# Other unread matmuls in the first attention, semaphores cleared inside later blocks, and the expert gates ahead of the mixing

## Chip, cores and metric

The kernel runs on all 8 cores of one Trainium2 chip. Two cores share one of the four batch entries: both compute attention for its 1024 tokens, and in the last feed-forward each takes one half of them. The metric is the device time in microseconds of the slowest core; the time of a kernel is the median of its runs.

## What is computed

```python
x = x + attn_a(layernorm(x))   # 16 heads of 8, bias log(exp(-|pos_i - pos_j|) + 1e-8), 1024 tokens
x = x + ffn(layernorm(x))      # expert-mixed weights, below
x = x + attn_b(layernorm(x))   # 16 heads of 64, causal, alibi, 2 null keys, l2-normed q and k
x = x + ffn(layernorm(x))
...
h = relu(x @ gate_w1.T + gate_b1)
g = (h @ gate_w2.T + gate_b2).mean(over tokens)        # 8 gates for the batch entry
mW1, mb1 = W1 + sum_e g_e TW1_e, b1 + g @ Tb1
mW2, mb2 = W2 + sum_e g_e TW2_e, b2 + g @ Tb2
out = gelu(x @ mW1.T + mb1) @ mW2.T + mb2
```

## The kernel before

The program is a sequence of blocks. A block holds one instruction queue for each engine, written out by hand, with waits on semaphores between them; a block ends when all its engines have ended. In order they are: `project_a` (layernorm, q, k and v of the first attention), `attend_a` (the first attention), `ffn` with `project=True` (output projection, gates, feed-forward, and the norms for the next attention), one block for the whole second attention, and `ffn` with `project=False`. After `project_a`, after `attend_a` and after the first `ffn` stands a block more, made by `restart`, in which SyncE clears the semaphores that the block before used.

`project_a` splits q and k into three bf16 parts, writes them to DRAM and reads them back in another layout (`aa_q`, `aa_k`), partly from ScalarE's queue. TensorE's last work in it is the sum of squares of the null keys (`psT`, line 279).

`attend_a` works on 8 pairs of heads in 128 steps g. For a step TensorE makes two score matmuls (line 1072), 51 rows by 512 columns, ScalarE takes the exponential of each (line 979), and four steps later TensorE multiplies them with the values (line 1136), in fp32 over 128 rows. The maxima that the exponential subtracts are computed ahead: for each use u two bf16 matmuls of 48 rows (line 1080) fill one of two buffers `psM`, and VectorE reduces it (line 993). Eight uses make a group; its maxima go over GpSimd's splitting, a turning on TensorE (line 1104), a copy on ScalarE and a small DMA into rows of `aa_q`, and the scores of the group wait for that DMA. TensorE does the first 14 uses (`LEAD`) before the first step, and from then on each step g also holds use g + 14.

Between these TensorE has matmuls whose result nobody reads. In the kernel before they are `keep_busy` (line 1096), bf16, with 48 rows and 512 columns: two behind each use of the lead from the sixth on (`SPARE_FROM`, `SPARE_EACH`), six behind the lead (`SPARE`), two in each of the steps 1 to 3, and four and eight around the turning of the last output. In `ffn` they are `unread` (line 637), fp32 with 128 rows and 256 columns, on the identity.

In `ffn` TensorE turns the sorted output into token order (line 611), projects it (620), turns the normalised x (627) and computes the gate layer (632). `expert_gates` (647) gives what VectorE needs for `mixer` (437); `mix` (670) adds the weighted expert weights to the base weights, in two halves for each of the two weights. `gates` (652, 653) gives g in two layouts from `hwide` (430), for the biases and for `second_bias` (659, 660). `up` (682) feeds ScalarE's gelu (582), `down` (689) multiplies with the second weights, and VectorE adds the result to x (471) and, in the first `ffn`, takes the statistics for the next norm. Each half of the tokens has four `up` and four `down`. SyncE issues there the DMAs of the expert weights `tw1` and `tw2` (2 MB each) and of four weights of the second attention.

Of the kernel before, what the change touches and what calls it, by code (L numbers as in the profile page):

```python
# [49 lines left out]


A_RUNS = [(5, 1), (3, 2), (0, 3)]

PROJECT_SEMS = ("x_loaded0 x_loaded1 w_loaded scaled var_ready std_ready xn_ready xn_turned xnT_copied qk_ready "
                "v_ready v_copied v_zeroed pos_loaded part1 rest_ready part2 part3q part3k step null_landed null_sq null_summed null_rooted stored0 "
# [14 lines left out]
def project_a(nc, t, d):  # L70


    with ExitStack() as c:
# [180 lines left out]
        @block.tensor  # L254
        def _(pe):
            m = nc.tensor

            def turn_xn(j):
                pe.wait_ge(s["xn_ready"], j + 1)
                for i in range(j * H, (j + 1) * H):  # L260
                    ins = m.transpose(psT[:, i * P:(i + 1) * P], xn[:, i, :], t["identf"][:])
                ins.then_inc(s["xn_turned"], 1)

            pe.wait_ge(s["w_loaded"], 32)
            turn_xn(0)
            turn_xn(1)
            pe.wait_ge(s["scaled"], 1)
            for j in range(2):
                pe.wait_ge(s["xnT_copied"], j + 1)
                for i in range(2):  # L270
                    m.matmul(psQK[i][:, cols(j)], wqkv[:, i * D:i * D + D], xnT[:, cols(j)], start=True, stop=True)\
                     .then_inc(s["qk_ready"], 1)
            for i in range(NT):
                ins = m.matmul(psV[:, i * P:(i + 1) * P], xnT[:, i * P:(i + 1) * P], wqkv[:, 2 * D:3 * D],
                               start=True, stop=True)
            ins.then_inc(s["v_ready"], 1)
            pe.wait_ge(s["null_sq"], 1)

            m.matmul(psT[:, 0:HB * NNULL], halves[:], sq[:].rearrange("p h n -> p (h n)"), start=True, stop=True)\
             .then_inc(s["null_summed"], 1)  # L280


class Steps:
# [34 lines left out]
def ffn(nc, t, d, to, name, project):  # L318
# [3 lines left out]
    with ExitStack() as c:  # L322
# [64 lines left out]
        with nc.Block() as block:  # L387
# [214 lines left out]
            def _(pe):  # L602
# [113 lines left out]
                        unread(2)  # L716
                unread(1)
                expert_gates()
                pe.wait_ge(s["mix_ready"], 1)
                mix(0, 0)  # L720
                gates()
                mix(0, 1)
                second_bias()
                if not project:
# [7 lines left out]
                if project:  # L732
                    up(1, 0)
                    up(1, 1)
                    pe.wait_ge(s["mw2_ready"], 2)
                    for i in range(H):
                        down(0, i)
                        if i % 2:
                            up(1, 2 + i // 2)
                else:  # L740
                    pe.wait_ge(s["gelu"], FB - 1)
                    unread(1)
                    pe.wait_ge(s["mw2_ready"], 2)
# [13 lines left out]
            @block.sync  # L757
            def _(sp):
                if project:
                    for n in ("tw1", "tw2"):  # L760
                        sp.dma_start(t[n][:], d[n]).then_inc(s[n + "_loaded"], 16)
                    for n in BIG:
                        sp.dma_start(t[n], d[n]).then_inc(s["also_loaded"], 16)
                    sp.wait_ge(s["also_loaded"], 16 * len(B_WEIGHTS))
                if to is not None:
                    out = to[0].rearrange("(t p) e -> p t e", p=P)
                    for j in range(2):

                        sp.wait_ge(s["x_done"], j + 1)
                        sp.dma_start(out[:, j * H // 2:(j + 1) * H // 2], piece(j)[0]).then_inc(s["stored"], 16)  # L770
                    sp.wait_ge(s["stored"], 32)


def attend_a(nc, t, d):
# [17 lines left out]
    RING = 8  # L792
    SPLIT = 9
    NULLS_AT = 7
    SPARE = 6
    SPARE_FROM = 5
    SPARE_EACH = 2

    def events(g):

# [31 lines left out]
    with ExitStack() as c:  # L832
# [217 lines left out]
        def _(pe):  # L1050
# [42 lines left out]
            def keep_busy(out, h, count=1):  # L1093

                for _ in range(count):
                    mm.matmul(out, head(q, qk_rows[h], h, 0, P), head(k, qk_rows[h], h, 0, 512), start=True, stop=True)

            def turn_max(G):

                n = taken["turn", G]  # L1100
                pe.wait_ge(m_split, 5 * G + 5)
                if G > 0:
                    pe.wait_ge(exp_done, n - 2)
                mm.transpose(psS[n % 3][:, 0:P // 2].bitcast(BF16), mparts[:], t["identb"][:]).then_inc(s_ready, 1)
# [34 lines left out]
                ins.then_inc(pv_done, 1)  # L1139

            pe.wait_ge(consts, 16 * A_CONSTS)
            for u in range(LEAD):
                free_for(u)
                max_score(u, 0)
                max_score(u, 1).then_inc(use_ready, 1)
                if u == FIRST_TURN:
                    turn_max(0)
                if u >= SPARE_FROM:
                    keep_busy(psS[2][:], 1, SPARE_EACH)
            keep_busy(psS[2][:], 1, SPARE)  # L1150
            last = number["out", NPAIR - 1]
            for g in range(TOTAL):
                u = g + LEAD
                for h in range(2):
                    score(g, h)
                    if u < TOTAL:
                        if h == 0:
                            free_for(u)
                        ins = max_score(u, 1 - h)
                        if h:  # L1160
                            ins.then_inc(use_ready, 1)
                    elif u >= TOTAL + 2:
                        if h == 0 and u == TOTAL + 2:
                            pe.wait_ge(use_done, last - 1)
                        keep_busy(psM[last % 2][:, (1 - h) * 512:(2 - h) * 512], 1 - h)
                if g >= LAG and (g < STEPS or g % STEPS != LAG):
                    if g >= STEPS and g % STEPS == LAG + 1:
                        values(g - LAG - 1)
                    values(g - LAG)
                elif g < LAG and g > 0:  # L1170
                    keep_busy(psO[:], 0, SPARE_EACH)
                if turn_behind(g) is not None:
                    turn_max(turn_behind(g))
                for kind, which in events(g):
                    if kind == "out":
                        turn_out(which)
            for g in range(TOTAL - LAG, TOTAL):
                values(g)
            pe.wait_ge(exp_done, len(scored))
            keep_busy(psS[0][:], 0, 4)  # L1180
            turn_out(NPAIR - 1)
            keep_busy(psS[0][:], 0, 8)

# [235 lines left out]
def project_b(nc, block, t, d, hf, last_out):  # L1421
# [18 lines left out]
    @block.sync  # L1440
    def _(sp):
        if last:

            sp.wait_ge(last["o_ready"], 2 * HALF)

        if hf == 0:
            sp.dma_start(t["qb"][DB:B_M, :, :], d["b_qrows"].unsqueeze(1).broadcast_to([B_M - DB, HALF, L]))\
              .then_inc(s["rows"], 16)
        rows = d["b_krows"][hf]
        sp.dma_start(t["kb"][DB:B_ROWS, :, :], rows).then_inc(s["rows"], 16)  # L1450
        sp.dma_start(t["kc"][DB:B_M, :, :], rows[0:B_M - DB]).then_inc(s["rows"], 16)

        def double(i):

            cols = slice(i * 2 * P, (i + 1) * 2 * P)
            sp.wait_ge(s["k_lo_moved"], 16 * i + 16)
            sp.dma_start(t["ka"][DB:P, :, cols], t["ka"][0:DB, :, cols]).then_inc(s["k_hi_doubled"], 16)

        for i in range(NT // 2):

            cols = slice(i * 2 * P, (i + 1) * 2 * P)
            if i < NT // 2 - 1:
                sp.wait_ge(s["qa_done"], 2 * i + 2)
                sp.dma_start(t["qb"][0:DB, :, cols], t["qa"][0:DB, :, cols]).then_inc(s[f"rows{i}"], 16)
            if i > 0:
                double(i - 1)
            sp.wait_ge(s["ka_done"], 2 * i + 2)
            if i < NT // 2 - 1:
                sp.dma_start(t["kc"][0:DB, :, cols], t["ka"][0:DB, :, cols]).then_inc(s[f"rows{i}"], 16)
            sp.dma_start(t["kb"][0:DB, :, cols], t["ka"][DB:P, :, cols]).then_inc(s["k_lo_moved"], 16)  # L1470
        double(NT // 2 - 1)
# [551 lines left out]
        out.add(dve, 1)  # L2023


def restart(nc, *sems):

    numbers = sorted(s.num for group in sems for s in group.values())

    starts = [n for n in numbers if n - 1 not in numbers]  # L2030
    ends = [n + 1 for n in numbers if n + 1 not in numbers]
    with nc.Block() as block:
        @block.sync
        def _(sp):
            for start, end in zip(starts, ends):
                sp.sem_clear(range(start, end))


def attention_b(nc, t, d):

    with ExitStack() as c:
# [41 lines left out]
def hybrid_layer(nc, d):  # L2083
    def sb(c, n, s, dt): return c.enter_context(nc.sbuf_tensor(n, s, dt))
    half = {"identh": F16, "upper": BF16, "lower": BF16}
    with ExitStack() as whole:
# [15 lines left out]
        with ExitStack() as first:  # L2102
# [3 lines left out]
            with ExitStack() as c:  # L2106
# [12 lines left out]
                with ExitStack() as p:  # L2119
                    t["sems_p"] = {n: p.enter_context(nc.semaphore("pa_" + n)) for n in PROJECT_SEMS}  # L2120
                    project_a(nc, t, d)
                    restart(nc, t["sems_p"])
                attend_a(nc, t, d)
                restart(nc, t["sems_a"])
            with ExitStack() as c:
                t["tw1"], t["tw2"] = (sb(c, n, [P, NE, FF], F32) for n in ("tw1", "tw2"))
                ffn(nc, t, d, None, "f1", True)
            restart(nc, t["sems_f"])
        with ExitStack() as last:
            t["qa"], t["ka"] = (sb(last, "tb_" + n, [P, HALF, L], F16) for n in ("qa", "ka"))  # L2130

# [162 lines left out]
```

## Time and profile before

| | us |
|---|---|
| median of 3 runs | 601.59 |
| the three runs | 602.84, 591.78, 601.59 |
| the profiled execution, its own time | 597.62 |
| its span on the slowest core (core 3) | 595.8 |
| TensorE matmul busy | 547.1 (92%) |
| VectorE busy | 440.9 (74%) |
| ScalarE busy | 415.5 (70%) |

All times of rows are counted from the start of the span. The time of the profiled execution lies 1.8 us above the span. PE is TensorE, PEld its weight loads, DVE VectorE, ACT ScalarE, POOL GpSimd, SP SyncE; a q behind the name means the sequencer of the engine. PEclk is the clock that TensorE was granted, as a share of 2.4 GHz. An fp32 matmul leaves two records, so x8 is four matmuls; some records can be missing. The duration of a merged row ends with its last record, and neighbouring rows overlap where matmuls are pipelined.

### The profile page before, as it was taken

To read this page: it belongs to the slowest core of one execution; us is meant where nothing else is said; L and a number is where in the kernel's file an instruction comes from. 1 tells how busy PE (TensorE), PEld (TensorE's weight loads), DVE (VectorE), ACT (ScalarE), POOL (GpSimd) and SP (SyncE) were. 2 spreads that over 40 slices of the span, in tenths; PEclk is the share of its full clock that TensorE was granted. 3 is DMA by queue.
4 is the path that set the end of the run, shared out by engine and by line. 5 is a ranking of instruction groups with operands and counts; after the bars stand their busy time and mean duration, and the time that the engine had idled before them with its cause. 6 is when DMAs were issued, how large, how long until landed. Compare 5 with 4: busy or idle time off the path is not lost. (4 is left out here: it accounts for less than half of the span.)

```text
span 595.8 us, 16580 instructions; the slowest of 8 cores (587.6 to 595.8 us)
## 1 busy us (share of the span) xinstructions
PE 547.1 (92%) x6585; PEld 348.0 (58%) x6585; DVE 440.9 (74%) x787; ACT 415.5 (70%) x821; POOL 279.5 (47%) x387
## 2 busy tenths in 40 slices
PE   4299999999999998999889999999979999999987
PEld 2133233333333345574447889998438788989864
DVE  4696999999998014259886888885997689987361
ACT  3506988998899813447664777888778298899742
POOL 5124556755674420108634555553773265666230
PEclk9655999999999989998786888888899799999999
DMA  4420201111201057013350000000245000000430
GB/s 122 141 52 23 59 21 53 54 53 43 64 3 43 3 147 277 2 32 66 93 133 21 3 3 3 3 4 7 59 100 131 20 4 4 3 4 4 152 133 18
DMA packets 30300, 32.16 MB, mean 54 GB/s; under 512 B 7309, under 2 KB 24983, under 8 KB 29599
## 3 DMA queue, kind: packets, MB, share of 16 engines
q1 hardware_dynamic: 30057, 30.91, 18.5%
q8 instruction: 53, 0.87, 0.6%
q10 hardware_dynamic: 168, 0.20, 0.1%
q14 instruction: 22, 0.18, 0.1%
HBM read 21.73 MB, written 1.84 MB: 40 GB/s over the span
## 5 line engine op out<-in xcount | busy, mean ns | idle before, releaser
L979 ACT ACTIVATE aa_prob<-aa_psS 128x512 f32<-128x512 f32 x256 | 139.0, 596 | 26.7 <-PE aa_psS L1072 23.9
L993 DVE TENSOR_REDUCE aa_mx<-aa_psM 128x2 f32<-128x1024 f32 x128 | 148.9, 1219 | 9.7 <-PE aa_psM L1080 9.1
L1837 ACT ACTIVATE tb_hi<-b_psS 128x512 f16<-128x512 f32 x144 | 87.1, 605 | 37.2 <-PE b_psS L1731 31.8
L1889 POOL TENSOR_TENSOR tb_lo<-tb_full,tb_hi 128x512 f16<-128x512 f32 x64 | 73.9, 1157 | 78.3 <-ACT tb_full L1837 77.9
L1380 DVE TENSOR_REDUCE tb_nm<-b_psM 128x1 f32<-128x512 f32 (+7 forms) x128 | 92.6, 753 | 16.0 <-PE b_psM L1357 13.7
L1730 PE MATMUL b_psS<-tb_qa,tb_ka 128*128 128x128 f16 x576 | 93.5, 230 | 1.4 <-DMA tb_qb<-tb_turned 0.4
L1731 PE MATMUL b_psS<-tb_qb,tb_kb 94*128 94x128 f16 x576 | 93.6, 231 | 0.0
L1080 PE MATMUL aa_psM<-aa_k,aa_q 48*128 48x512 bf16 x256 | 82.4, 420 | 11.6 <-DMA aa_k<-parts 9.1
L1072 PE MATMUL aa_psS<-aa_q,aa_k 51*128 51x512 bf16 x256 | 83.7, 396 | 4.3 <-ACT aa_prob L979 3.6
L1837 ACT ACTIVATE tb_full<-b_psS 128x512 f32<-128x512 f32 x144 | 87.0, 604 | 0.0
L1765 PE MATMUL b_psO<-tb_v,tb_hi 128*128 128x65 f16 x576 | 70.0, 199 | 0.9 <-POOL tb_lo L1889 0.9
L1910 DVE TENSOR_TENSOR tb_lo<-tb_full,tb_hi 128x512 f16<-128x512 f32 x80 | 56.1, 701 | 18.4 <-ACT tb_full L1837 17.0
L1767 PE MATMUL b_psO<-tb_v,tb_lo 128*128 128x65 f16 x576 | 69.7, 198 | 0.0
L1766 PE MATMUL b_psO<-tb_v,tb_hi 128*128 128x64 f16 x576 | 69.6, 197 | 0.0
L927 POOL TENSOR_TENSOR aa_prob<-aa_prob,aa_near 128x256 f32<-128x256 f32 x64 | 46.4, 730 | 41.1 <-ACT aa_prob L979 41.1
L1730 PEld LDWEIGHTS b_psS<-tb_qa,tb_ka 128*128 128x128 f16 x576 | 58.1, 103 | 3.3 <-ACT tb_full L1837 1.8
L1765 PEld LDWEIGHTS b_psO<-tb_v,tb_hi 128*128 128x128 f16 x576 | 56.9, 101 | 5.1 <-issue 1.1
L1731 PEld LDWEIGHTS b_psS<-tb_qb,tb_kb 94*128 94x128 f16 x576 | 59.5, 103 | 0.3 <-issue 0.3
L1766 PEld LDWEIGHTS b_psO<-tb_v,tb_hi 128*128 128x128 f16 x576 | 56.2, 101 | 1.1 <-issue 0.4
L1355 PE MATMUL b_psM<-tb_kc,tb_qb 91*128 91x512 f16 x192 | 55.0, 362 | 1.9 <-DVE tb_null L1315 0.8
L1767 PEld LDWEIGHTS b_psO<-tb_v,tb_lo 128*128 128x128 f16 x576 | 55.9, 100 | 0.0
L1072 PEld LDWEIGHTS aa_psS<-aa_q,aa_k 51*128 51x128 bf16 x256 | 17.4, 95 | 44.2 <-ACT aa_prob L979 37.4
(263 smaller groups left out, 1100.8 us busy)
## 6 DMA issues: line engine op xcount, KB each, us to landing
tw<-in_tw_dram SPq DMA_DIRECT2D x2, 2048.0 KB, 12.7
perm<-in_perm_dram SPq DMA_DIRECT2D x8, 256.0 KB, 3.0
tb_kb<-tb_ka SPq DMA_DIRECT2D x8, 256.0 KB, 3.8
tb_ka<-tb_ka SPq DMA_DIRECT2D x8, 256.0 KB, 3.7
tb_qa<-in_tw_dram SPq DMA_DIRECT2D x1, 2048.0 KB, 9.9
tb_ka<-in_tw_dram SPq DMA_DIRECT2D x1, 2048.0 KB, 15.0
parts<-pa_parts SPq DMA_DIRECT2D x3, 512.0 KB, 3.0
tb_qb<-tb_qa SPq DMA_DIRECT2D x6, 256.0 KB, 3.1
```

The lines of the kernel that those rows point to most:

```text
L979: nc.scalar.activation(prob[:, g % RING, h, :], psS[n % 3][:], ACT.Exp).then_inc(exp_done, 1)
L993: v.tensor_reduce(mx[:, part, :, tile], buffer_of(("max", u))[:].rearrange("p (h q) -> p h q", h=2), AX.X, ALU.max, negate=True).then_inc( ...
L1072: mm.matmul(psS[n % 3][:], head(k, rows[h], i * 2 + h, kb * P, (kb + 1) * P), head(q, rows[h], i * 2 + h, half * 512, half * 512 + 512), s ...
L1080: return mm.matmul(buffer_of(("max", u))[:, h * 512:h * 512 + 512], head(q, qk_rows[h], p * 2 + h, qb * P, (qb + 1) * P), head(k, qk_rows[ ...
L1380: ins = v.tensor_reduce(nm[:, q:q + 1], M[:, col:col + (q + 1) * P], AX.X, ALU.max, negate=True)
L1730: m.matmul(out, row("ka", P, n, *keys), row("qa", P, n, *queries), start=True, stop=False)
L1731: ins = m.matmul(out, row("kb", B_ROWS, n, *keys), row("qb", B_ROWS, n, *queries), start=False, stop=(q != kb))
L1765: m.matmul(out, hi[:, r, cols], v1, start=False, stop=False, skip_group_check=True)
L1766: m.matmul(out[:, 0:DB], hi[:, r, cols], v2, start=False, stop=False, skip_group_check=True)
L1767: ins = m.matmul(out, lo[:, r, cols], v1, start=False, stop=(q == kb), skip_group_check=True)
L1837: a.activation(to[:, r, :], psS[(par + u) % 2][:], ACT.Exp).then_inc(s["exp_done"], 1)
L1889: p.tensor_tensor(lo[:, r, :], full[:, r, :], hi[:, r, :], ALU.subtract).then_inc(s["lo_pool"], 1)
```

## The change

It has four parts. In the first attention the unread bf16 matmuls of 48 rows are replaced by `fill`, fp32 matmuls of the identity with `aa_near` over all 128 rows; two of them (512 columns) come ahead of the first maximum, one of 384 columns behind every use of the lead, and eight of 512 columns stand at the end of `project_a`. `restart` has no block of its own any more: SyncE clears the semaphores of `project_a` and `attend_a` at the head of its queue in the first `ffn`, and those of `ffn` at the head of its queue in the second attention. In both `ffn` the gates come ahead of the first mixing. In the first `ffn` the last two `up` of the second half of the tokens come behind `down(0, 0)` and `down(0, 1)` instead of behind `down(0, 1)` and `down(0, 3)`.

```diff
+A_UNREAD = 8
@@ project_a, tensor, behind null_summed
+            for _ in range(A_UNREAD):
+                m.matmul(psT[:, 512:1024], t["identf"][:], xnT[:, 0:512], start=True, stop=True)
+
+def restart(sp, *sems):
+    numbers = sorted(s.num for group in sems for s in group.values())
+    starts = [n for n in numbers if n - 1 not in numbers]
+    ends = [n + 1 for n in numbers if n + 1 not in numbers]
+    for start, end in zip(starts, ends):
+        sp.sem_clear(range(start, end))
@@ ffn, tensor
                 expert_gates()
+                gates()
                 pe.wait_ge(s["mix_ready"], 1)
                 mix(0, 0)
-                gates()
                 mix(0, 1)
@@
                     for i in range(H):
                         down(0, i)
-                        if i % 2:
-                            up(1, 2 + i // 2)
+                        if i < 2:
+                            up(1, 2 + i)
@@ ffn, sync
                 if project:
+                    restart(sp, t["sems_p"], t["sems_a"])
@@ attend_a
-    SPARE = 6
-    SPARE_FROM = 5
-    SPARE_EACH = 2
+    FILL = 384
@@
+            def fill(out, cols, count=1):
+                for _ in range(count):
+                    mm.matmul(out[:, 0:cols], t["identf"][:], near[:].rearrange("p t e -> p (t e)")[:, 0:cols],
+                              start=True, stop=True)
@@
             pe.wait_ge(consts, 16 * A_CONSTS)
+            fill(psS[2], 512, 2)
             for u in range(LEAD):
                 free_for(u)
                 max_score(u, 0)
                 max_score(u, 1).then_inc(use_ready, 1)
                 if u == FIRST_TURN:
                     turn_max(0)
-                if u >= SPARE_FROM:
-                    keep_busy(psS[2][:], 1, SPARE_EACH)
-            keep_busy(psS[2][:], 1, SPARE)
+                fill(psS[2], FILL)
@@
                 elif g < LAG and g > 0:
-                    keep_busy(psO[:], 0, SPARE_EACH)
+                    fill(psO, 256)
@@
             pe.wait_ge(exp_done, len(scored))
-            keep_busy(psS[0][:], 0, 4)
+            fill(psS[0], 512)
             turn_out(NPAIR - 1)
-            keep_busy(psS[0][:], 0, 8)
+            fill(psS[0], 512, 2)
@@ project_b, sync
         if hf == 0:
+            restart(sp, t["sems_f"])
@@ the old restart, with a block of its own, and its three calls
-    with nc.Block() as block:
-        @block.sync
-        def _(sp):
-            for start, end in zip(starts, ends):
-                sp.sem_clear(range(start, end))
-                    restart(nc, t["sems_p"])
-                restart(nc, t["sems_a"])
-            restart(nc, t["sems_f"])
```

## Rows read from the trace of the kernel before

**Rows 1.** Cores: span and mean granted clock of each.

```profile
core 0: 589.7 us, clock 0.948
...
core 3: 595.8 us, clock 0.904
```

**Rows 2.** Stretches of core 3: length, PE busy (records), PEclk, DMA share, GB/s.

```profile
17.50:20.70 3.20, 0.01 (x1) 0.95 0.79 296
20.70:26.60 5.90, 0.00 (x0) 0.50 0.56 173
...
32.00:45.00 13.00, 12.85 (x41) 0.50 0.21 45
45.00:57.00 12.00, 12.00 (x60) 0.50 0.09 25
...
58.00:70.00 12.00, 12.00 (x137) 1.00 0.17 50
...
215.10:218.50 3.40, 3.40 (x9) 0.52 0.75 193
...
330.00:390.00 60.00, 60.00 (x1044) 0.81 0.01 3
```

**Rows 3.** Timeline of PE: start, duration, instruction, count [idle before, releaser].

```profile
13.70 1.02 PE L271 MATMUL pa_psq<-pa_xnT,pa_w 128*128 128x512 f32 x2
14.56 1.02 PE L271 MATMUL pa_psk<-pa_xnT,pa_w 128*128 128x512 f32 x2
...
17.20 0.31 PE L279 MATMUL pa_psT<-pa_nsq,pa_halves 128*128 128x32 f32 x2
26.62 1.03 PE L1080 MATMUL aa_psM<-aa_k,aa_q 48*128 48x512 bf16 x4 [9.11 <-DMA aa_k<-parts]
...
43.13 2.34 PE L1096 MATMUL aa_psS<-aa_k,aa_q 48*128 48x512 bf16 x5
44.85 0.60 PE L1072 MATMUL aa_psS<-aa_q,aa_k 51*128 51x512 bf16 x1
...
53.11 1.08 PE L1136 MATMUL aa_psO<-aa_prob,aa_vst 128*32 128x256 f32 x8
...
58.15 0.39 PE L1072 MATMUL aa_psS<-aa_q,aa_k 51*128 51x512 bf16 x1
...
59.26 0.39 PE L1072 MATMUL aa_psS<-aa_q,aa_k 51*128 51x512 bf16 x1
```

**Rows 4.** Timeline of DVE, 26 to 72.

```profile
27.27 9.15 DVE L993 TENSOR_REDUCE aa_mx<-aa_psM 128x2 f32<-128x1024 f32 x8 [1.16 <-PE aa_psM L1080]
...
62.35 0.17 DVE L1004 TENSOR_TENSOR aa_most<-aa_mx 128x8 f32<-128x8 f32 x1
```

**Rows 5.** Timeline at the first boundary, ACT.

```profile
25.92 1.28 ACT L952 ACT_TABLE_LOAD   x1 [0.61 <-PEq L2032]
```

**Rows 6.** Timeline at the last boundary, DVE.

```profile
571.54 0.87 DVE L399 BATCH_NORM_STATS2 norm_stats<-x 128x6 f32<-128x128 f32 x4 [0.32 <-PEq L2044]
```

**Rows 7.** Timeline of SP, first issue behind the first maxima's DMA.

```profile
41.17 0.75 SPq L67 DMA_DIRECT2D aa_q<-parts  x2
```

**Rows 8.** Timeline of core 3, PE, head of the first feed-forward.

```profile
215.10 6.07 PE L611 MATMUL f_psT<-perm,opart 128*128 128x512 f16 x20 [0.63 <-PEq L2032]
```

**Rows 9.** The same of core 5.

```profile
216.15 4.48 PE L611 MATMUL f_psT<-perm,opart 128*128 128x512 f16 x20 [0.63 <-PEq L2032]
```

**Rows 10.** Timeline of PE, first feed-forward of core 3.

```profile
234.81 1.07 PE L670 MATMUL f_psD<-tw,f_mixer 128*32 128x256 f32 x16 [0.46 <-DVE f_mixer L437]
235.81 0.39 PE L652 MATMUL f_psG<-gw,f_hwide 128*128 128x8 f32 x2
...
236.35 1.03 PE L670 MATMUL f_psD<-tw,f_mixer 128*32 128x256 f32 x13
...
251.68 3.84 PE L689 MATMUL f_psD<-f_mw,f_u 128*128 128x128 f32 x32 [0.78 <-ACT f_u L582]
```

**Rows 11.** Timeline of DVE, first feed-forward of core 3.

```profile
255.63 0.69 DVE L471 TENSOR_TENSOR x<-x,f_psD 128x512 f32<-128x512 f32 x1 [0.57 <-PE f_psD L689]
```

More of the change, by code:

```diff
@@ L2023, in _ @@
         out.add(dve, 1)
[L2026 to L2031, printed above, removed]
-    with nc.Block() as block:
-        @block.sync
-        def _(sp):
-            for start, end in zip(starts, ends):
-                sp.sem_clear(range(start, end))
 def attention_b(nc, t, d):
```

## The prediction, made before the changed kernel ran

> **What bounds the kernel now.** I read the cores first [rows 1]: core 3 is the slowest at 595.8 us with a mean granted clock of 0.904, core 0 needs 589.7 at 0.948. The stretches of core 3 [rows 2] say where: at 0.81 in the second attention (330 to 390), while the mean of core 0 leaves no room for so long a stretch at 0.81. That pair of cores sets the end, and six microseconds of the span hang on a state that the same program does not show on other cores.
>
> The same view shows the stretch that the change is about. From 20.7 to 57 us the granted clock is 0.50, that is 1.2 GHz, although from 32 to 57 TensorE is busy for 24.85 of 25 us [rows 2]. What it does there are 48-row bf16 matmuls: maxima (L1080) and `keep_busy` (L1096) [rows 3]. The first 128-row fp32 values come at 53.11, and in 58 to 70 the clock is 1.00. Before that it fell shortly ahead of 20.7 (mean 0.95 from 17.5 to 20.7, then 0.50 [rows 2]); the last matmul of the projection had ended at 17.5 (17.20 + 0.31 [rows 3]).
>
> Who is last in this stretch? VectorE's timeline [rows 4]: eight maxima in 9.15 us, 1.144 each back to back. The first starts at 27.27 and the 24th has ended at 62.35. That is 35.1 us for work that takes 3 x 9.15 + 0.17 = 27.6. So VectorE stood for 7.5 us, and it waited for TensorE: a turn of the lead from u = 5 on holds four matmuls of about 0.43 at half clock (five `keep_busy` in 2.34 [rows 3]), 1.7 us against 1.144. After 62 VectorE has its pace of (9.15 + 0.17) / 8 = 1.165 per step; TensorE's own is 58.15 to 59.26 = 1.11 at full clock [rows 3]. So what the lead loses is not made good later, and what it gains stays.
>
> **The change, part by part.** *Eight unread matmuls behind the null sums.* A 128-row fp32 matmul of 512 columns takes 0.86 at clock 1.00 (starts at 13.70 and 14.56 [rows 3]), 1.71 at half. Eight run from 17.5 to 24.4. Their cover: nothing of TensorE is due before the next block, and ScalarE holds the projection's block open until 25.92 - 0.61 = 25.31 [rows 5]. Cost nothing; if the clock were at half there, 13.7 us and the block would end at 31.2, 5.9 later.
>
> *The boundary.* With a restart block between, ScalarE waited 0.61 [rows 5]; the one boundary without, before the last feed-forward, cost VectorE 0.32 [rows 6]. So each removed block is worth 0.3 us. At the first boundary nothing of it is won for the maxima by itself, as TensorE waited there for a DMA of `aa_k` until 26.62 [rows 3]. But two 512-column fills are now queued ahead of the first maximum: 25.31 + 0.32 = 25.63, + 1.72 = 27.35, and VectorE begins at about 27.85 instead of 27.27: **-0.6**.
>
> *The lead.* A turn is two maxima (0.21 each) and a fill of 384 columns (0.64): 1.07 at full clock, under VectorE's 1.144. So VectorE sets the pace. The first score needs the maxima's DMA, which had landed by 41.17 [rows 7], 3.7 us before TensorE came to the score at 44.85 [rows 3]; now TensorE is there at 27.85 + 12 x 1.144 + 0.17 + 0.43 + 0.64 = 42.8, and the DMA, 0.6 later than before, at 41.8: still early. In steps 1 to 3 four bf16 matmuls and a 256-column fill take 1.28, 0.14 over VectorE's pace, 0.4 in all. I put all stalls at 0.5. The 24th maximum then ends at 27.85 + 27.6 + 0.5 = 55.95, against 62.35: **6.4 us**. Bounds: 3.4 if the clock falls once more (below), 7.0 if no stall and no late start of the lead comes.
>
> *Full rows at the end of the first attention.* There the old fills (L1096) ran, and on core 3 the clock stood at 0.52 from 215.1 to 218.5 [rows 2]. So twenty records of the turning of the output took 6.07 [rows 8]; on core 5 4.48 [rows 9]. The new ones take the same time (four times 0.21 against one of 0.86, eight against two) but over all rows. Gain between 0 and 1.6, as the wait ends in the chain projection, norm, gate. I take the upper end, **1.6**: the values, also fp32 over 128 rows, run up to 210.6, and the clock is 1.00 where they recur at 58 to 70 [rows 2].
>
> *Semaphores.* Two more boundaries lose their block: 2 x 0.3 = **0.6**. The clears now stand at the head of SyncE's queue, ahead of the DMAs of `tw1`, `tw2` and the four weights in the feed-forward and ahead of `qb`, `kb`, `kc` in the second attention. They wait for nothing; some tenths at most for DMAs that are needed much later (`tw1` at 234.8, issued near 215).
>
> *Gates ahead of the mixing, in both feed-forwards.* TensorE stands 0.46 before the mixing, for `mixer` [rows 10]. `hwide` is ready before `mixer`, so the gates run in that gap. They took 236.35 - 235.81 = 0.54 between the two mixings, which are on the path to `up`. Now 0.1 of them sticks out: 0.4 each, **0.8**. Bounds 0 (if something holds `up` that I don't see) and 1.1.
>
> *`up(1, 2)` and `up(1, 3)` earlier.* TensorE's wait of 0.78 for the last gelu goes [rows 10]. But `down(0, *)` ends one `up`, 0.86, later, and VectorE's first addition hangs on it. The chain behind was held by ScalarE's table load, which comes earlier, so only some 0.25 of the 0.86 reach it; VectorE stood 0.57 before its second addition at 255.63 [rows 11]. 0.57 - 0.25 = **0.3**. Bounds -0.3 and 0.6.
>
> Sum: 6.4 + 1.6 + 0.6 + 0.8 + 0.3 = **9.7 us**, 597.6 to 587.9 for the profiled execution. The four known times are 591.8, 597.6, 601.6, 602.8. Their spread is of the size that the 0.81 stretch makes (6 us between cores 0 and 3), so I take the time from the middle of the four, 599.7, and forecast **590**. The median shown, 601.6, less 9.7 would be 591.9.
>
> The page "TensorE: Matmul & The Clock Gate" of the Trainium skill (Part 1, the note on the peak-current limiter) states that three cores of a die in dense matmuls take the whole die to 13/16, and that it depends on the data. The trace agrees on the level (0.81) but not on the reach: cores 2 and 3 have it, core 0 of the same die does not. It speaks against a change that puts dense fp32 matmuls on all cores ahead of the first attention; third rival. The same page (Part 1, "What's actually happening") has the clock set by how busy the PE has been; by that alone the old fills would have served as well as the new ones, and rows 2 speak against it.
>
> **Rivals.** *First: the clock falls once more*, either in the pause from 24.4 to 25.6 (longer on cores whose ScalarE ends later) or in step 0, which has no fill. For: it fell after 17.5. Against: there TensorE had stood for about 3 us before the clock went down [rows 2]. Price: the two first fills 1.7 later and one or two turns at 2.13 instead of 1.144 until it rises, 3 us: gain 6.7, **593**.
>
> *Second: the 0.81 state stays away*, as it did on core 0. Nothing in the change does it; in numbers the fastest known time, 591.8, less 9.7: **582**.
>
> *Third, slower: the 0.81 state comes in the lead*, since all cores now run over full rows from 17.5 on. Place: each step of the first attention. TensorE's 1.11 becomes 1.11 / 0.81 = 1.37, over VectorE's 1.165: 0.2 x 128 = 26 us on top of the forecast: **616**. It decides from a clock of 1.11 / 1.165 = 0.95 downwards. Against: the fills multiply an identity, and the clock was 1.00 from 58 to 70.
>
> *Fourth: the change doesn't do what it says*, the fills don't hold the clock. Then a turn takes 0.85 + 1.28 = 2.13, the lead ends at 25.6 + 3.4 + 14 x 2.13 = 58.9 instead of 44.85, 14 us later, less the 3.3 of the other parts: **610**.
>
> **How the numbers follow.** Forecast 0.57, first rival 0.13, second 0.20, third 0.07, fourth 0.03. The forecast's own range is 585 to 595, by the bounds of the lead, of the turning and by the state. For 8 in 10: 581 (second rival) to 598 (first rival with 5 of state); beyond lie the slow ones. This kernel's measurement can tell about 2% from no change, that is 589.6. Faster by more: the second rival and some four tenths of the forecast, 0.20 + 0.24 = 0.44; slower 0.10; the rest 0.46.
>
> **What would show it.** The clock 1.00 from 14 to 214 in every core; the 24th maximum ended near 56; the first score near 43; the turning of the output in 4.5 on all cores; 0.32 at each boundary; no gap before the mixing. Wrong if the clock column shows 0.50 or 0.81 between 25 and 57, or if maxima in the lead start more than 1.2 apart.

## The result and the profile after

The changed kernel runs in 592.76 us, median of six runs (583.79 to 633.17), the kernel before in 601.48 on the same chip (591.23 to 602.84). The ratio is 0.9877, 95% interval 0.9849 to 0.9906: 1.2% faster, and by the 2% bound of this measurement no change. It is taken over the runs in which no pair of cores and no die stood at a lower clock (three such runs of the changed kernel, 584.2 in the mean, against 591.5), so 591.88, 593.64, 593.65 and 633.17 are not in it. The forecast was 590, in a range of 581 to 598. The same kernel timed again on another chip, in five rounds, gave 581.33 against 590.79, ratio 0.9831 [0.9818, 0.9845].

The cores of the profiled execution of after, which took 591.88 us (span and mean granted clock of TensorE; they answer to [rows 1]):

```profile
core 0: 590.1 us, clock 0.937
...
core 3: 577.7 us, clock 0.985
```

Core 1 needs 589.6, the others 576.3 to 580.6. A granted clock of 0.81 (the 0.81 state from here on) is there again, on another pair (cores 0 and 1; before: 2 and 3). A stretch of core 0 (length, TensorE busy and records, granted clock, DMA share, GB/s):

```profile
400.00:500.00 100.00, 96.23 (x1142) 0.80 0.18 44
```

It lasts some 160 us in both, from 269 to 429 before and from 403 to 564 after, and costs 7.5 us before and 11.4 after: the second attention of that pair takes 307.2 against 299.7, and 311.1 against 299.7. The slowest cores differ by 595.8 - 590.1 = 5.7 us; with these prices taken off, 588.3 and 578.7, by 9.6. The Trainium skill's page "TensorE: Matmul & The Clock Gate", Part 1 (the note on the peak-current limiter), has a whole die at 13/16 in such a state. The level agrees; the reach in these two profiles does not, while four profiles of another chip have it on a whole die (below).

The same view of core 3 of after:

```profile
17.50:24.50 7.00, 7.00 (x20) 1.00 0.75 249
24.50:25.50 1.00, 0.30 (x1) 1.00 0.39 94
27.50:32.00 4.50, 4.50 (x17) 1.00 0.30 71
48.00:56.00 8.00, 8.00 (x97) 1.00 0.20 59
212.00:240.00 28.00, 26.53 (x170) 1.00 0.59 205
```

The clock is 1.00 where [rows 2] have 0.50 from 20.7 to 57 and 0.52 at 215. TensorE's timeline of the same core (start, duration, instruction, count, idle before and releaser) shows what holds it:

```profile
17.69 7.11 PE L284 MATMUL pa_psT<-pa_xnT,identf 128*128 128x512 f32 x16
...
25.66 1.95 PE L1114 MATMUL aa_psS<-aa_near,identf 128*128 128x512 f32 x4 [0.85 <-PEq L75]
27.54 0.39 PE L1093 MATMUL aa_psM<-aa_k,aa_q 48*128 48x512 bf16 x2
27.86 0.91 PE L1114 MATMUL aa_psS<-aa_near,identf 128*128 128x384 f32 x2
28.71 0.39 PE L1093 MATMUL aa_psM<-aa_k,aa_q 48*128 48x512 bf16 x2
...
38.76 0.23 PE L1123 MATMUL aa_psS<-identb,aa_mparts 128*128 128x128 bf16 x1 [0.35 <-POOL aa_mparts L931]
...
44.28 0.39 PE L1085 MATMUL aa_psS<-aa_q,aa_k 51*128 51x512 bf16 x1
...
208.99 4.48 PE L625 MATMUL f_psT<-perm,opart 128*128 128x512 f16 x20 [0.30 <-PEq L845]
...
226.65 0.39 PE L666 MATMUL f_psG<-gw,f_hwide 128*128 128x8 f32 x2
...
227.11 1.97 PE L684 MATMUL f_psD<-tw,f_mixer 128*32 128x256 f32 x32
...
240.65 5.52 PE L703 MATMUL f_psD<-f_mw,f_u 128*128 128x128 f32 x48
...
255.26 1.10 PE L1435 MATMUL b_psM<-wb_big,xqT 128*128 128x512 f32 x2 [0.30 <-PEq L401]
```

VectorE's timeline, to be held against [rows 4]:

```profile
27.98 9.38 DVE L1006 TENSOR_REDUCE aa_mx<-aa_psM 128x2 f32<-128x1024 f32 x8 [2.16 <-PE aa_psM L1093]
...
56.68 0.17 DVE L1017 TENSOR_TENSOR aa_most<-aa_mx 128x8 f32<-128x8 f32 x1
```

The unread matmuls bridge the pause to 24.8, the two fills follow at 25.66. The first eight maxima take 9.38 instead of 9.15: they have TensorE's pace, 28.71 - 27.54 = 1.17. At 38.76 TensorE has stood 0.35 for GpSimd's splitting of the first maxima (`aa_mparts`). The turning of the output takes 4.48, not 6.07 [rows 8]; the gates run in the gap that [rows 10] show as 0.46, the mixing's 32 matmuls behind them; the last 48 `down` matmuls have no wait of 0.78 left among them.

By stage, median of the eight cores in one profiled execution each (the last row ends with VectorE's last addition):

| stage | before | after | difference |
|---|---|---|---|
| first maximum starts at | 27.36 | 27.81 | +0.45 |
| to the end of the 24th maximum | 35.22 | 28.71 | -6.5 |
| to the start of the first feed-forward | 152.69 | 152.30 | -0.39 |
| to `mixer` (core 5 before: 17.81) | 19.48 | 17.81 | -1.67 |
| to the first `up` | 3.48 | 2.88 | -0.60 |
| to VectorE's second addition | 17.68 | 17.34 | -0.34 |
| to the second attention | 8.84 | 8.28 | -0.56 |
| second attention | 299.70 | 299.76 | +0.06 |
| last feed-forward | 22.03 | 21.39 | -0.64 |

The second attention starts 9.4 us earlier in the mean (255.27 against 264.68), and 0.64 come behind it: 10.0.

### The profile page after: what moved, and what is told of

The parts are those of the page before. It is cut to its first block and busy times, and to the rows that moved or that the text cites. A ratio compares the mean times of both kernels' runs of the same rounds, so it can differ in the third digit from the quotient of the medians.

```text
span 590.1 us, 16581 instructions; the slowest of 8 cores (576.3 to 590.1 us)
## 1 busy us (share of the span) xinstructions
PE 550.4 (93%) x6603; PEld 353.4 (60%) x6603; DVE 440.3 (75%) x787; ACT 415.3 (70%) x821; POOL 280.8 (48%) x387
## 3 DMA queue, kind: packets, MB, share of 16 engines
q1 hardware_dynamic: 30057, 30.91, 19.1%
## 5 line engine op out<-in xcount | busy, mean ns | idle before, releaser
L992 ACT ACTIVATE aa_prob<-aa_psS 128x512 f32<-128x512 f32 x256 | 138.7, 596 | 20.7 <-PE aa_psS L1085 17.8
L1085 PE MATMUL aa_psS<-aa_q,aa_k 51*128 51x512 bf16 x256 | 80.7, 382 | 4.5 <-ACT aa_prob L992 3.7
L1093 PE MATMUL aa_psM<-aa_k,aa_q 48*128 48x512 bf16 x256 | 72.8, 382 | 0.0
```

The source lines that it names most:

```text
L992: nc.scalar.activation(prob[:, g % RING, h, :], psS[n % 3][:], ACT.Exp).then_inc(exp_done, 1)
L1085: mm.matmul(psS[n % 3][:], head(k, rows[h], i * 2 + h, kb * P, (kb + 1) * P), head(q, rows[h], i * 2 + h, half * 512, half * 512 + 512), s ...
L1093: return mm.matmul(buffer_of(("max", u))[:, h * 512:h * 512 + 512], head(q, qk_rows[h], p * 2 + h, qb * P, (qb + 1) * P), head(k, qk_rows[ ...
```

## The experiments

Each time and ratio is that of the slowest core. The mean of the eight cores' spans stands beside it where it says more. The runs were made on three chips, each with the kernel before next to them; a time is compared with the before of its own chip unless it is said otherwise.

**The fills alone**: the changed kernel with the gates, the order of `up` and the three restart blocks as before.

```
-                gates()
                 pe.wait_ge(s["mix_ready"], 1)
                 mix(0, 0)
+                gates()
...
-                        if i < 2:
-                            up(1, 2 + i)
+                        if i % 2:
+                            up(1, 2 + i // 2)
```

> The kernel before with the full-row fp32 fills alone (restart blocks, gates and the order of up as before). My account: the lead gives 5.7, the end of the first attention 0.1, the turning of the output at full clock 1.6: 7.4 us, so about 0.988 of before. Rival, the small edits carry most of it: under 4 us, above 0.993. Clock 1.00 from 14 us on to the second attention in both.

Measured: 586.07 against 591.18, ratio 0.9906 [0.9880, 0.9932]; mean of the cores 580.84 against 587.77, so -6.9. The stage of the lead is 28.71 as in the whole change, and `mixer` to `up` 3.48 as before. The fills carry the larger part.

On this chip half of the cores are slower in the first feed-forward. The same stretch of cores 0 and 4:

```profile
244.00:256.00 12.00, 12.00 (x71) 0.81 0.00 0
244.00:256.00 12.00, 11.22 (x75) 1.00 0.00 1
```

All of cores 0 to 3 stand at 0.81 for some 15 us here, and so they do in the three other profiles of this chip (the next experiment, the one without the two first fills and the one with 48 rows). From the first `up` to the second attention they need 29.0 us, cores 4 to 7 26.5. The kernel before was not profiled on this chip, so it is open how much of this its 587.77 holds. Cores 4 to 7, which were spared it, gained 7.5 in the mean, cores 0 to 3 6.4.

**All but the fills**: `keep_busy` in all its places as before, neither the eight unread matmuls nor the two first fills.

```
-            fill(psS[2], 512, 2)
...
-                fill(psS[2], FILL)
+                if u >= 5:
+                    keep_busy(psS[2][:], 1, 2)
+            keep_busy(psS[2][:], 1, 6)
```

> The changed kernel with the bf16 48-row matmuls of before in place of every fill: semaphores, gates and up order alone. My account: 0.6 from two boundaries, 1.2 from the gates in two feed-forwards, 0.5 from the order of up: 2.3 us, about 0.996 of before, with the clock at 0.50 from 21 to 57 and again behind the first attention. Rival, the parts need each other (a boundary won is lost on a DMA or on a clock that falls): no gain, 1.000.

Measured: 589.81 against the same 591.18, ratio 0.9974 [0.9953, 0.9995]; mean of the cores -2.5. Its stretch of core 3 is that of before, and the lead is 35.2:

```profile
32.00:45.00 13.00, 12.85 (x41) 0.50 0.20 40
```

The two parts give 6.9 + 2.5 = 9.4 by the mean of the cores; the whole gave 10.1 on another chip. That they add up is not shown closer than to a microsecond: cores 4 to 7 alone give 7.5 + 3.6 = 11.1, cores 0 to 3, with their 15 us at 0.81, 6.4 + 1.4 = 7.7. Some 0.6 of the 2.5 is luck: four cores kept the clock at the end of the first attention here, with the old matmuls, and one did before.

**The changed kernel again, next to three variants.**

> The changed kernel itself once more, for the spans of all its cores beside those of the kernel before. The stages sum up to 9.8 us for each core, the time of the slowest core fell by 7.4. If the spread between cores eats the rest, the mean over the cores falls by 9 to 10 us and the slowest core by 7 to 8 here too. Rival, the second attention became longer on every core: the mean over the cores falls by 7 to 8 as well.

Measured: 581.33 (579.79 to 581.39) against 590.79 (589.85 to 591.34), ratio 0.9831 [0.9818, 0.9845]; mean of the cores -10.1, slowest core -9.8. In the profile of this run cores 4 and 5 stand at 0.81 for some 12 us from 265 on and then at 0.50 until 281, cores 2 and 3 at 0.81 for 4 us from 263 on, and no core for longer. Core 4:

```profile
265.00:280.00 15.00, 13.38 (x58) 0.75 0.24 62
```

The slowest core is then only 1.6 us above the mean, and the difference in the mean is the sum of the stages. The first ratio, taken on another chip from a few undisturbed runs whose cores have a mean of 579.4 (here 577.45), shows 2 us less of it; why is open.

**Without the two first fills.**

```
-            fill(psS[2], 512, 2)
```

> The changed kernel without the two 512-column fills ahead of the first maximum. If they only delay, the first maximum comes at once when the keys have landed, some 0.8 earlier than in the changed kernel, the clock stays at 1.00 and the time falls by 0.8 (0.1%). Rival: TensorE then stands for about 2 us ahead of the lead and the clock falls to 0.50 there; the lead loses 2 to 4 us until it rises again.

Measured: 587.27, ratio to the 591.18 of before 0.9941 [0.9919, 0.9962]. The first maximum comes 0.9 earlier than after (27.03 in the mean), but on seven of eight cores the clock falls somewhere between 24 and 39; the 24th maximum ends at 58.04 in the mean against 56.6. Core 5, the stretches and then TensorE's timeline:

```profile
24.00:27.00 3.00, 1.07 (x5) 1.00 0.36 103
27.00:31.00 4.00, 4.00 (x11) 0.62 0.22 53
31.00:36.00 5.00, 5.00 (x12) 0.63 0.54 116
36.00:40.00 4.00, 4.00 (x16) 1.00 0.02 4
```

```profile
26.80 0.39 PE L1093 MATMUL aa_psM<-aa_k,aa_q 48*128 48x512 bf16 x2 [1.93 <-DMA aa_k<-parts]
...
28.50 1.65 PE L1114 MATMUL aa_psS<-aa_near,identf 128*128 128x384 f32 x2
```

TensorE stood 1.93 us for the DMA, and a fill takes 1.6 instead of 0.85 for a while. Core 3 alone kept its clock and ended the group of the 16th maximum at 45.86; in the profile of after it was 47.35. So seven cores need a cover here; how small it can be shows in the last trial.

**Without the eight unread matmuls.** `A_UNREAD = 0`.

> The changed kernel without the eight matmuls at the end of the projection. TensorE then stands from 17.5 to 25.6, the clock is at 0.50 from about 21, the two first fills take 3.4 instead of 1.7, and turns take 2.1 until the clock rises some 3 to 5 us after 25.6: the 24th maximum ends 3 to 5 us later than in the changed kernel. Rival, the two first fills alone are enough: under 1 us.

Measured: 583.32 in one run beside the 581.33. The clock is at 0.50 for ten microseconds on all cores, from 18.5 to 20.5 on, and is back at 1.00 by 29.5 to 31.5. Core 5:

```profile
14.00:18.00 4.00, 3.38 (x22) 1.00 0.19 65
18.00:30.00 12.00, 4.59 (x7) 0.57 0.51 170
30.00:36.00 6.00, 6.00 (x21) 1.00 0.47 99
```

The two fills now run at half clock (four records in 3.75), the first maximum is at 29.6, the 24th ends at 58.56 in the mean, 2.0 later than with them (56.53). I had expected 3 to 5. The clock is back about when I thought, but by then little more than the two fills has run at half clock: the first maximum is 1.8 late, and the 24th only 0.2 more.

**The same fills over 48 rows.** Type, columns and count stay; only the rows that the matmul reads are fewer (the eight in the projection stay full).

```
-            def fill(out, cols, count=1):
+            def fill(out, cols, count=1, at=0):
...
-                    mm.matmul(out[:, 0:cols], t["identf"][:], near[...][:, 0:cols], ...)
+                    mm.matmul(out[:, 0:cols], t["identf"][at:at + 48], near[...][at:at + 48, 0:cols], ...)
...
-            fill(psS[2], 512, 2)
+            fill(psS[2], 512, 2, 64)
...
-                fill(psS[2], FILL)
+                fill(psS[2], FILL, 1, 64)
```

The two first fills and those of the lead lie on rows 64 to 111, the others on rows 0 to 47.

> The changed kernel with every fill of the first attention cut to 48 rows, still fp32 with the same columns and so the same time at a given clock. If it is the rows that hold the clock, it falls to 0.50 within some us of 25 and each turn of the lead takes 2.13 instead of 1.165: the first score comes near 58 instead of 44, and the time is 10 to 13 us over the changed kernel. Rival, it is fp32 against bf16 that matters: clock 1.00 and no difference.

Measured: 593.98 in one run; the 24th maximum ends at 64.5 in the mean (61.9 to 67.9), 7.9 later than after. On three cores the clock falls at 27.5 to 28.5, on the others at 32.5 to 34. Core 3, stretches, TensorE and VectorE:

```profile
29.00:32.00 3.00, 2.82 (x13) 1.00 0.33 88
32.00:36.00 4.00, 3.81 (x15) 0.77 0.52 110
36.00:40.00 4.00, 4.00 (x12) 0.50 0.04 9
50.00:55.00 5.00, 5.00 (x25) 0.50 0.00 0
```

```profile
27.92 0.81 PE L1114 MATMUL aa_psS<-aa_near,identf 48*128 48x384 f32 x2
...
28.78 0.81 PE L1114 MATMUL aa_psS<-aa_near,identf 48*128 48x384 f32 x2
...
30.53 0.39 PE L1093 MATMUL aa_psM<-aa_k,aa_q 48*128 48x512 bf16 x2
30.76 0.80 PE L1114 MATMUL aa_psS<-aa_near,identf 48*128 48x384 f32 x2
31.66 0.39 PE L1093 MATMUL aa_psM<-aa_k,aa_q 48*128 48x512 bf16 x2
```

```profile
63.16 0.17 DVE L1017 TENSOR_TENSOR aa_most<-aa_mx 128x8 f32<-128x8 f32 x1
```

TensorE is busy for 2.82 of 3.00 us and 3.81 of 4.00 when the clock falls, and without a gap behind it, and the clock stays at 0.50 all the same, until the 128-row values run. With type, columns and count kept, it is the rows that decide. Whether 16-bit matmuls over all rows would have held it in the lead was not tried, but the second attention has no fp32 matmul between 330 and 390, only 16-bit ones over 91 to 128 rows, and core 3 of after shows there:

```profile
330.00:390.00 60.00, 59.11 (x1177) 1.00 0.02 4
```

The Trainium skill's page "TensorE: Matmul & The Clock Gate", Part 1 ("What's actually happening"), lets the clock follow how busy TensorE has been; with 48 rows it is busy for 4.00 of 4.00 us and stays at 0.50, so busy time alone does not do it.

The first score comes at 44.3 to 50.1, not near 58 as I had expected, and the 24th maximum is 7.9 late and not 10 to 13. One reason is that five cores keep the clock until 32.5 or longer. The other is that the fill on rows 64 to 111 lies partly beside the maxima on rows 0 to 47. At full clock TensorE's own turn is 28.78 - 27.92 = 0.86, against 1.17 after (the 1.13 from 30.53 on is VectorE's pace, for which TensorE waits there), at half clock 1.71 instead of 2.13. The last fills have 48 rows too, and the stretch to `mixer` is 19.1 in the mean instead of 17.8. The 12.7 us between 593.98 and the 581.33 of another chip hold all this and the 0.81 of this chip; they are no measure of the expectation.

**The tail of the first attention as before.** `keep_busy(psS[0][:], 0, 4)` and `(…, 8)` in place of the last three fills.

> The changed kernel with the bf16 48-row matmuls of before around the turning of the last output of the first attention. If their rows make the clock fall behind them, it stands at 0.50 for 3.4 us in the head of the feed-forward on most cores and the stretch from its start to the mixer is 19.4 instead of 17.8. Rival, the long fills of the lead changed the phase and the tail's rows don't matter: 17.8 on all cores.

Measured: 582.61 in one run. From the start of the feed-forward to `mixer` by core: 17.80, 20.53, 19.50, 19.42, 17.83, 17.81, 20.24, 19.21; the clock fell between 207 and 216 on five of eight cores. Core 1:

```profile
207.00:212.00 5.00, 4.70 (x14) 0.58 0.39 105
212.00:216.00 4.00, 4.00 (x14) 0.67 0.98 393
```

So the 1.67 belongs to these three fills. A core that keeps its clock without them gains nothing from them, one that loses it gains 1.4 to 2.7.

**The old order of `up`.** `if i % 2: up(1, 2 + i // 2)`.

> The changed kernel with up(1, 2) and up(1, 3) where they were. The first addition to x comes 0.86 earlier, the second 0.3 later, counted from the first up; TensorE waits 0.78 for the last gelu again. From the second addition to the second attention the stretch stays 8.28. Rival, the order of up is also what shortened that stretch: 8.6 to 8.8.

Measured: 582.80 in one run. First `up` to the first addition 12.20 (after: 13.06), to the second 17.69 (17.34), and from there to the second attention 8.42 (8.28): the order is worth 0.34 + 0.14. TensorE's timeline, then VectorE's, of core 3:

```profile
243.31 3.84 PE L703 MATMUL f_psD<-f_mw,f_u 128*128 128x128 f32 x32 [0.78 <-ACT f_u L596]
```

```profile
247.26 0.69 DVE L485 TENSOR_TENSOR x<-x,f_psD 128x512 f32<-128x512 f32 x1 [0.57 <-PE f_psD L703]
```

Both waits of [rows 10, 11] are back, to the hundredth.

**One restart block back**, behind the first feed-forward.

> The changed kernel with the semaphores of the first feed-forward cleared in a block of their own again. If that block is what the boundary lost, the stretch from the second addition to the second attention grows from 8.28 by 0.3 to 0.4, the rest is the same. Rival: by the whole 0.56, so that the order of up has no part in it.

Measured: 582.06 in one run; second addition to second attention 8.67 instead of 8.28, all else the same. TensorE, core 3, against 0.30 in the row at 255.26 above:

```profile
255.41 1.10 PE L1435 MATMUL b_psM<-wb_big,xqT 128*128 128x512 f32 x2 [0.68 <-PEq L2131]
```

A block that clears semaphores costs 0.38 to 0.39 us.

**Full-row matmuls among the null scores of the second attention.** This goes beyond the change: the clock still falls there (below).

```
-    null_scores_b(nc, t, hf, range(1, HALF), null_scores_at(t, NULLS % 2, 0)).then_inc(s["use_ready"], 1)
+    for n in range(1, HALF):
+        ins = null_scores_b(nc, t, hf, (n,), null_scores_at(t, NULLS % 2, 0))
+        if not hf and n < HALF - 1:
+            unread_b(nc, t, t["psO0"][:], 1)
+    ins.then_inc(s["use_ready"], 1)
```

> The changed kernel with one unread 128-row matmul of 512 columns more behind the null scores of each of six heads, in the first half of the second attention, where two-column matmuls run for 3 us and the clock then stands at 0.50 for 7 us on every core. If the 0.50 goes, 1 to 3 us less than the changed kernel on every core, and less spread. Rival, the six cost their 1.3 us and the clock falls all the same: 1 us more.

Measured: 584.09 against 590.79, ratio 0.9889 [0.9875, 0.9902], worse than the change alone. The second attention takes 299.2 to 302.5 us by core, median 301.3, against 299.1, and near 303 the clock is at half for about 10 us on five cores (14 on one of them) and 7 on the rest, where the second timing of the changed kernel has 7 and, on core 6, 3. The idea failed; the added work only lengthens the stretch.

**One fill of 512 ahead, and 320 columns per turn.**

```
-    FILL = 384
+    FILL = 320
...
-            fill(psS[2], 512, 2)
+            fill(psS[2], 512, 1)
```

> The changed kernel with one 512-column fill ahead of the first maximum instead of two, and 320 columns instead of 384 behind each use. If the clock holds, the first maximum comes 0.8 earlier and a turn is VectorE's 1.144 instead of TensorE's 1.165 (0.3 in 14): 1.1 us under the changed kernel, 0.981 of before. Rival, the shorter cover lets the clock fall in the first turns, as without the two: 2 to 3 us over the changed kernel.

Measured: 581.29, ratio 0.9811 [0.9795, 0.9827], which the 2% bound leaves undecided between faster and the same; the five runs that enter it lie at 578.48 to 582.00, the other three at 591.15 to 616.68; mean of the cores 576.15 (changed kernel 577.45, before 587.57). The second attention starts at 253.45 instead of 255.18, 1.7 earlier, and up to there the clock is 1.00 on all cores. So one 512-column fill was cover enough, in this one profile. Core 3, TensorE and VectorE:

```profile
27.81 0.39 PE L1093 MATMUL aa_psM<-aa_k,aa_q 48*128 48x512 bf16 x2
28.13 0.81 PE L1114 MATMUL aa_psS<-aa_near,identf 128*128 128x320 f32 x2
28.86 0.39 PE L1093 MATMUL aa_psM<-aa_k,aa_q 48*128 48x512 bf16 x2
```

```profile
27.18 9.14 DVE L1006 TENSOR_REDUCE aa_mx<-aa_psM 128x2 f32<-128x1024 f32 x8 [1.31 <-PE aa_psM L1093]
...
55.12 0.17 DVE L1017 TENSOR_TENSOR aa_most<-aa_mx 128x8 f32<-128x8 f32 x1
```

TensorE's turn is 1.05, VectorE's eight maxima are back at 9.14, and the 24th ends 1.56 before that of after. By the mean of the cores (-11.4 on its chip, against -10.1) this is the best version of the study, though its interval overlaps that of the changed kernel.

## Why the prediction came out as it did

**What bounds the kernel: right.** TensorE at half clock in the lead was what VectorE waited for. With the clock at 1.00 the 24th maximum comes 6.1 us earlier in the mean (62.72 to 56.65), and what was gained there is still whole at the start of the feed-forward. Core 3, whose rows the sum was made from, gained 5.7 (62.35 to 56.68).

**The eight unread matmuls: right.** They take 7.11 for 6.9, and ScalarE's first instruction of the next block comes at 25.61. The forecast cost of nothing holds.

**The boundary: right, the price of a block too low.** The late start was forecast at 0.6 and is 0.54 in the mean. A removed block is worth 0.39, not the 0.3 of 0.61 less 0.32; the two rows that differ by a block alone have 0.68 and 0.30. The second of the two removed blocks was put back by itself, the first was not: its 0.39 is the difference of the stage.

**The lead: the size right, the pace wrong.** "VectorE sets the pace" is the step that failed. I put a turn at 0.21 + 0.21 + 0.64 = 1.07. From start to start the pair of maxima takes 0.32 and the 384-column fill 0.85, together 1.17, so TensorE sets the pace, 0.02 above VectorE. A turn holds 0.10 more than its columns, and about the same with 320 of them (1.05 for 0.43 + 0.53 = 0.96). The durations of runs of equal matmuls, from which I took the columns' price, don't show it; that it comes from the alternation is argued. The trial with 320 columns gives VectorE its 9.14 again, and there the 24th maximum ends 27.95 behind the start of the first instead of 28.71, so the 384 columns cost 0.76. The sum had 27.6 + 0.5 = 28.1 for this stretch: the 0.5 for stalls covered only a part. Why the net came so near all the same (6.1 in the mean for 6.4) is partly luck, as the other cores had lost a little more before than core 3.

The first score came at 44.28, not 42.8. From 27.54 fourteen turns at TensorE's 1.17 end at 43.9, which is 1.0 of the 1.5. The other 0.4 is a wait that the prediction did not have: on every core TensorE stands 0.35 for GpSimd's splitting of the first maxima (the row at 38.76) and then turns them. VectorE starves for 0.23 behind it, and TensorE's pairs of maxima start 1.60 apart there (38.02 and 39.62), over the 1.2 that was named as a sign of being wrong. The DMA behind the first maxima had gone by 42.04 (41.8 forecast) and held nothing up.

The upper bound of the gain was mis-added too: 6.4 with no stall (0.5) and no late start (0.6) is 7.5, not 7.0.

**Full rows at the end of the first attention: right.** 1.67 on seven cores for the forecast 1.6, nothing on core 5, where [rows 9] had shown it. Putting the old tail back brought the fall back on five of eight cores.

**The gates: right in kind, too small.** 0.60 and 0.64 for 0.4 each. I had let 0.1 stick out; the gates go into the gap whole, and `mixer` is what the mixing waits for as before. No run puts the gates back alone: 0.60 is seen where everything else of that stretch is equal (3.48 with the old order, 2.89 in every profile with the new), 0.64 is the whole of the last stage, in which nothing else changed.

**`up` earlier: right.** 0.34 at the second addition for 0.3, and 0.14 more behind it. As forecast, the first addition is later, by the whole 0.86, and it does not matter.

**The sum** was 9.7 and is 6.1 + 1.5 (the mean over the cores) + 0.8 + 1.2 + 0.5 = 10.1, as the 10.1 of the second timing.

**The base of the 590 was wrong, and the distance from it partly luck.** I took 599.7, the middle of the known times, and called their spread (11 us, not 6) that of the 0.81 stretch. The runs fall into groups: before at 591.2 to 591.8 and at 601.4 to 602.8, after at 583.8 to 584.4 and at 591.9 to 593.7, with one at 633. In the second group of after a pair of cores has a mean clock of 0.933 to 0.937, in the first none has. The median lies in the second group because three of the six runs are in it and one above it. Base and sum would both have to be taken within a group: the second fell by 8.7 (medians 601.48 and 592.76), the first by 7.3. On this chip that is 1.0 to 2.4 less than the sum, and the reason stays open. That the 0.81 state cost 3.9 us more in the profiled execution of after than in that of before shows that it can move the time by more than this, not that it did. On the chip of the second timing, where it lasted some 12 us at most in the profile, the time was the second rival's, 581.3 for 582; its chance of 0.20 was low for such a chip.

**The rivals.** The first did not happen, but it is real: taking away either cover of the boundary makes it happen, for 1.4 and 2.0 us at the 24th maximum, against the 3 forecast. The third shows in no profile: 0.81 never came in the first attention, and with both covers the clock of the lead was 1.00 on all cores. The runs far above 600 were not profiled, so nothing is known of their lead. The nearest thing to the fourth is the 48-row trial, 594 and not 610; but there some cores kept their clock for a while, and 48-row fills lie partly beside the maxima.

## What to carry to other kernels

Look at the granted clock next to the busy share: a stretch in which TensorE is busy without a gap can run at half speed, and here it was matmuls over all rows, not more of them, that held the clock. A filler has to be sized by the turn that it makes (from its start to the next start, in the mix in which it will stand), with a margin under the pace of the engine that should lead. And a small gain should be summed per stage over all cores, since one pair of cores in the 0.81 state decides the time of the slowest core.

## What the runs showed of the hardware

- The clock also falls in the second attention, for 3 to 7 us each time, once for 10. Before, four to five times from 213 us on on the cores without the 0.81 state, at nearly the same places on all; after, three to six times and at places that differ by core (276 to 282 on five cores, 291 to 297 on three), and the second attention is spread over 297.7 to 302.0 (before: 299.4 to 300.1, without the pairs in the 0.81 state). Two places are common to the cores of after. A run of matmuls with two columns each (L1304, L1305, one every 0.025 us) comes at 301.2 to 304.9 on core 3 and again at 445.2 to 449.4, and the clock falls behind them: 1 to 5 us after the start of the first on seven cores (on core 5 it is at half from 299.5 on), 4 to 5 us after that of the second on the six that aren't at 0.81 already. Core 3 of after, stretches:

```profile
303.00:304.00 1.00, 1.00 (x46) 0.88 0.07 16
304.00:305.00 1.00, 1.00 (x42) 0.50 0.55 140
```

  That these tiny matmuls bring it on is argued from where it falls, not shown: the one trial on it made the stretch longer.
- The 0.81 state had several lengths and reaches: a pair of cores for 160 us (before and after), for 4 and for 12 us (second timing), and a whole die for 15 us (the first feed-forward on the chip of the first two experiments). In every profile that has it, it set in while fp32 matmuls over 128 rows ran: in `up` and `down` of the first feed-forward (242 to 253), or in or right behind a projection of the second attention (L1417 before, L1435 after; at 262 to 278 and at 403 to 410). Not every execution has it there, so what sets it off, what picks the cores and why it costs 7.5 us from 269 on and 11.4 from 403 on stays open.
- Matmuls on rows 64 to 111 and on rows 0 to 47 overlap in part: a turn of 1.07 us of columns takes 0.86 at full clock, and 1.71 for 2.13 at half. The Trainium skill's page "TensorE: Matmul & The Clock Gate", Part 3 ("The mechanism"), has tiles in different row groups overlap; the trace agrees, but only in part, since the 0.43 of the maxima would lie wholly beside the fill's 0.64 otherwise.
